# A shared network's input rows loaded a unit ahead, its down products two chunks behind

## The diff under test

The load of h2 is a function of its own, with a semaphore pair of its own; it is issued for unit u+2 where that of x1 is issued for unit u+1. The high split of h2 moves from after chunk 2 to after chunk 0, the low split to after chunk 1. Down products follow their chunk by two instead of one, and finish, with the copies of the weights beside it, moves from chunk 0 to chunk 2 of the next unit. In the middle stage and here, the separate semaphore steps of `stand_alone` between a wait and the instruction behind it are dropped.

```diff
+    LAG = 2
-        held = sem("p5_held")
-        in_done = [sem(f"p5_in{i}") for i in range(2)]
+        h2_in = [sem(f"p5_h2_in{i}") for i in range(2)]
+        x1_in = [sem(f"p5_x1_in{i}") for i in range(2)]
...
-            def load(u, slot):
+            def load_h2(u, slot):
                 sp.wait_ge(h2_done, u + 1)
+                sp.dma_start(h2[:, slot, :, :].rearrange("p c t -> p (c t)"), h2_dram[ds(u * P, P), :]) \
+                    .then_inc(h2_in[slot], 16)
+
+            def load_x1(u, slot):
                 sp.wait_ge(out_done, u + 1)
-                sp.dma_start(h2[:, slot, :, :].rearrange("p c t -> p (c t)"), h2_dram[ds(u * P, P), :]) \
-                    .then_inc(in_done[slot], 16)
                 sp.dma_start(x1[:, slot, :, :], x1_dram[ds(u * ST, ST), :].rearrange("(t p) d -> p t d", p=P)) \
-                    .then_inc(in_done[slot], 16)
+                    .then_inc(x1_in[slot], 16)
...
                     if not (last and slot):
-                        load(u + 1, 1 - slot)
+                        load_x1(u + 1, 1 - slot)
+                    if not last:
+                        load_h2(u + 2, slot)
                     sp.wait_ge(out_done, u + 1 + 2)
...
-            load(0, 0)
+            load_h2(0, 0)
+            load_h2(1, 1)
+            load_x1(0, 0)
...
             def gather(u, slot):
                 pool.wait_ge(got_used, u + 1)
-                stand_alone(pool, held)
                 pool.tensor_copy(at_now[:, slot, :].rearrange("p (i t) -> p i t", i=TOPK),
                                  made_at[:, ds(u * TOPK, TOPK), :]).then_inc(at_copied, 1)
                 pool.wait_ge(at_copied, u + 1)
-                stand_alone(pool, held)
...
-                    pool.wait_ge(in_done[slot], it * 32 + 32)
+                    pool.wait_ge(x1_in[slot], it * 16 + 16)
...
-                act.wait_ge(in_done[slot], turn_no * 32)
+                act.wait_ge(h2_in[slot], turn_no * 16)
...
-                        if i == 2 and not (last and slot):
+                        if i == 0 and not (last and slot):
                             high_rows(u + 1, 1 - slot, it + (1 + slot))
...
-                        if i == 0 and not (first and slot == 0):
+                        if i == LAG and not (first and slot == 0):
                             finish(u - 1, 1 - slot)
-                        if i == 0 and slot == 0:
+                        if i == LAG and slot == 0:
...
-                        if i == 2 and not (last and slot):
+                        if i == 1 and not (last and slot):
                             low_rows(u + 1, 1 - slot)
...
                         up(u, i, slot)
-                        if i > 0:
-                            down(u, i - 1, slot)
+                        if i >= LAG:
+                            down(u, i - LAG, slot)
                         elif not (first and slot == 0):
-                            down(u - 1, NC - 1, 1 - slot)
+                            down(u - 1, NC + i - LAG, 1 - slot)
...
-            down(NST - 1, NC - 1, 1)
+            for i in range(NC - LAG, NC):
+                down(NST - 1, i, 1)
```

More of the change, by code:

```diff
@@ L1238, in middle_stage @@
         ps_r, ps_all = ps_rank[:, 0:TPS, :], ps_rank[:, TPS, :]
-        held = sem("p3_held")
         consts = sem("p3_consts")
@@ L1429, in statistics @@
                 v.wait_ge(dve_own, u + 1)
-                stand_alone(v, held)
                 for t in range(TPS):
```

## What the kernel has to compute

```python
h = _layernorm(x) * (1 + cb) + sb                    # h2 in the kernel
# routed part: top 2 of 8 experts, weighted           # gathered and mixed
y = einsum('te,etd->td', combine, expert_out)
# shared network: 256 -> 704 -> 256
shared = (silu(h @ sw_gate) * (h @ sw_up)) @ sw_down
x = x + gb * (y + shared)                            # x is x1 in the kernel
```

## The kernel as it stood

| what | value |
| --- | --- |
| median of 3 runs | 3309.3 us (3305.76 to 3310.84) |
| profiled execution | 3308.82 us |
| its span | 3307.1 us |
| TensorE matmul busy, whole span | 2912.5 us (88%) |
| VectorE busy, whole span | 2518.0 us (76%) |
| TensorE in its last 20 us of the experts that were read (2800 to 2820) | 20.00 us busy at a granted clock of 1.00 |
| TensorE from 2956 to 2985, in the shared stage | 23.97 us of 29 busy at 0.98 |

### One profiled run, no edit

The page is one execution under the profiler, slowest core; times in us unless marked ns, Lnnn a source line. Parts: engine busy times, 40 slices in busy tenths (PEclk is TensorE's granted clock), DMA queues, the critical chain, the costliest instruction groups (busy, mean ns, idle before and its releaser), DMA issues. The chain is left out here.

```text
span 3307.1 us, 61435 instructions
## 1 busy us (share of the span) xinstructions
PE 2912.5 (88%) x22508; PEld 1616.0 (49%) x22508; DVE 2518.0 (76%) x4678; ACT 1588.5 (48%) x2160; POOL 884.5 (27%) x1100
## 2 busy tenths in 40 slices
PE   6885699999999999999999996873999999788888
PEld 3553133333333333333333325763888888677776
DVE  5885989888898888898888914664777777566665
ACT  2542166666676666666666782221444444111111
POOL 5773010111110111101111112664222222333332
PEclk8997699999999999999999997775999999899999
DMA  4776111122111212111221005664444455332332
GB/s 132 204 209 186 49 35 47 48 54 53 43 44 49 54 48 57 38 46 48 55 52 43 20 8 160 212 198 167 155 155 155 156 159 156 105 94 85 96 97 73
DMA packets 388533, 317.93 MB, mean 96 GB/s; under 512 B 112720, under 2 KB 374844, under 8 KB 388288
## 3 DMA queue, kind: packets, MB, share of 16 engines
q1 hardware_dynamic: 370752, 277.67, 29.4%
q0 software_dynamic: 12288, 33.57, 3.0%
q10 hardware_dynamic: 5248, 3.41, 0.4%
HBM read 196.89 MB, written 116.93 MB: 95 GB/s over the span
## 5 line engine op out<-in xcount | busy, mean ns | idle before, releaser
L903 ACT ACTIVATE probs<-ps_s 128x1024 f32<-128x1024 f32 (+3 forms) x1280 | 1077.9, 896 | 599.2 <-PE ps_s L1071 598.6
L926 DVE TENSOR_REDUCE piece_rest<-ps_m 128x1 f32<-128x512 f32 (+2 forms) x1260 | 748.8, 646 | 91.8 <-PE ps_m L1046 42.0
L1071 PE MATMUL ps_s<-q_st,k_st 50*128 50x512 bf16 (+7 forms) x5120 | 594.4, 346 | 19.0 <-ACT probs L903 15.2
L1086 PE MATMUL ps_o<-probs,vs 128*32 128x512 f32 (+3 forms) x5120 | 600.8, 541 | 4.3 <-POOL probs L883 1.2
L883 POOL TENSOR_SCALAR_AFFINE_SELECT probs<-probs 128x256 f32<-128x256 f32 x512 | 204.9, 406 | 1481.2 <-ACT probs L903 1476.0
L926 DVE TENSOR_REDUCE piece_late<-ps_m 128x1 f32<-128x512 f32 x900 | 548.8, 666 | 33.0 <-PE ps_m L1038 17.9
L1038 PE MATMUL ps_m<-k_st,q_st 48*128 48x512 bf16 (+3 forms) x2400 | 407.5, 353 | 65.8 <-DVE piece_rest L926 48.1
L1038 PEld LDWEIGHTS ps_m<-k_st,q_st 48*128 48x128 bf16 x2400 | 106.9, 93 | 651.8 <-DVE piece_rest L926 339.0
L1071 PEld LDWEIGHTS ps_s<-q_st,k_st 50*128 50x128 bf16 (+1 forms) x5120 | 224.1, 95 | 250.8 <-ACT probs L903 91.0
L1803 ACT ACTIVATE act_g<-ps_g 128x512 f32<-128x512 f32 x117 | 69.9, 597 | 279.5 <-PE ps_u L1895 279.5
L1840 DVE TENSOR_TENSOR hid_f<-act_g,ps_u 128x512 f32<-128x512 f32 x117 | 80.5, 688 | 126.8 <-ACT act_g L1803 126.8
(11 more groups left out here) (228 smaller groups left out, 5103.2 us busy)
## 6 DMA issues: line engine op xcount, KB each, us to landing
k_st<-qk_parts SPq DMA_DIRECT2D x768, 32.0 KB, 1.8
qk_parts<-parts SPq DMA_DIRECT2D x124, 192.0 KB, 2.9
q_st<-qk_parts SPq DMA_DIRECT2D x720, 32.0 KB, 1.8
x_r<-expert_rows SPq DMA_DIRECT2D x39, 512.0 KB, 4.6
expert_made<-made SPq DMA_DIRECT2D x39, 512.0 KB, 2.9
x_in<-in_L_attn_x_dram SPq DMA_DIRECT2D x32, 512.0 KB, 4.7
vs<-v_ones SPq DMA_DIRECT2D x64, 256.0 KB, 3.7
v_ones<-v_out SPq DMA_DIRECT2D x60, 256.0 KB, 4.7
```

The costliest lines, as they stand in the source:

```text
L903: act.activation(probs[:, u % PSLOTS, 2 * pair:2 * pair + 2, j * P:ST], ps_s[:, pair, :, j * P:ST], ACT.Exp, scale=SCALE).then_inc(exp_don ...
L926: v.tensor_reduce(dst, ps_m[:, bank, 0:n * w].rearrange("p (n w) -> p n w", n=n), AX.X, ALU.max) \
L1071: last = pe.matmul(ps_s[:, pair, z, j * P:ST], k_st[rows, slot, half, pair, kc * P:(kc + 1) * P], q_st[rows, slot, half, pair, qt * ST + j ...
L1086: last = pe.matmul(ps_o[h * VW:(h + 1) * VW, j * P:ST], vs[:, slot, kc, h * VW:(h + 1) * VW], probs[:, u % PSLOTS, h, j * P:ST], start=(kc ...
```

## Timing with the edit

New time over old: 0.9846, so faster.

The kernel after took 3259.91 us (3251.84 to 3264.57, 4 runs), the one before 3310.07 us in the same session; the ratio is 0.9846, 95% interval 0.9822 to 0.987. That is 1.5% faster, clear of the noise, and 3 us off the 3257 us forecast.

| stretch | before | after |
| --- | --- | --- |
| start to the first `rows` of the middle stage | 2029.9 us | 2029.4 us |
| first to last `rows` | 214.7 us | 230.0 us |
| last `rows` to the first split of the shared weights | 602.5 us | 605.9 us |
| that split to the last `y_out` (the shared stage) | 454.3 us | 389.1 us |
| last `y_out` to the end | 5.7 us | 5.7 us |

A forecast was written before the change was run, and what follows sets the result against it. TensorE was taken to bound the shared stage at 23.7 us a unit; 46.6 us idle plus 8 us lower clock gave 55, less some 3 us of stalls: 3309 - 52 = 3257 us, 8 times in 10 between 3245 and 3280.

The forecast's parts named there:

- its sum: Shared stage: 46.6 us of TensorE idle time plus 8 us of lower clock, so 55 us may go.
- priced at nothing: Middle stage: taking out the semaphore steps was expected to change the time by nothing.
- The bound: Shared stage: TensorE bounds each unit at 23.7 us; VectorE has only 20 us of work, so TensorE should run through.
- The 3 us of stalls: Shared stage: some 3 us of the gain expected back as short stalls, finish and mix standing in neighbouring chunks.
- the idle term: Shared stage: TensorE stood idle 46.6 us before the down products, nearly all for hid_low; this may go.
- The clock term: Shared stage: after the gaps the clock is lower, 0.96, 0.94 and 0.91 in three stretches, costing about 8 us.
- The cause of the waits: Shared stage: hid_low was late because ScalarE stood 81.8 us for the loads, with SiLU and VectorE queued behind.
- The rival named for the slower side: Shared stage: finish, mix and crowded DMA hold VectorE a chunk longer per unit; about 3325 us; slower given 0.03.

## Afterwards

### Why the prediction was right or wrong

The change made the kernel faster, 3310.07 to 3259.91 us, because the shared stage, from the first split of its weights to the last `y_out`, fell from 454.3 to 389.1 us: with h2 loaded a unit ahead and the hidden chunks given a second chunk of time, nearly all waiting of TensorE is gone. The forecast of 3257 us was close by luck: the gain in the shared stage came out 13 us larger than its sum, and the middle stage, priced at nothing, took back 10 to 15 us.

1. *The bound.* The prediction let TensorE bound the stage at 23.7 us a unit and run through. It does: a unit takes 23.60 us, with TensorE busy in all of it at a granted clock of 1.00. The 3 us of stalls expected back from finish and mix in neighbouring chunks did not come; TensorE's wait before the down products is 0.8 us in the whole stage.

2. *The size of the gain.* The sum had 46.6 us of idle time and 8 us of lower clock, 55 us. The stage gave 65.2 us, and both terms were too small. Each can be worked out from the starts of the stage's 2208 matmuls, against their spacing at full clock: twelve down products take 1.42 us, six gate or up products 1.39 or 1.36, 378 us for the stage. In the kernel before 55.0 us beyond that lie at its 44 gaps and 12.0 us between gaps, where matmuls follow each other more slowly; in the kernel after 1.1 and 0.7 us; the first and last 9 us of the stage are alike. So the idle term was 54 us and not 46.6. A down product is recorded as busy for 0.282 us, while twelve of them leave every 1.42 / 12 = 0.118 us; at every gap some 0.16 us of standing still counts as busy, for 44 gaps an estimate of 7 us. The clock term was 11 us and not 8: the sum took three stretches, 116 us in all, for the whole stage. The Trainium skill ("Perfetto Trace Analysis", Identifying the Most-Contended Engine) says that a matmul's busy time is a poor measure of how close a kernel is to roofline, because matmuls are pipelined. This trace agrees: matmuls count as busy for 398.1 us of the stage before, where 378 would do at full clock.

3. *The cause of the waits.* The prediction had hid_low, the low part of a hidden chunk, late because ScalarE stood 81.8 us for the loads. This was a part: 26.0 us of TensorE's waits stood right behind the split of the loaded h2, before the down products of chunk 3. With the loads early but the down products one chunk behind as before, these were gone and ScalarE waited for no load; yet the waits before chunk 4 grew from 16.6 to 32.7 us, and the stage took 443.5 us, only 10.8 us less. In 14 of the 16 units of that kernel one SiLU starts some 2.5 us late, 1.3 to 1.4 us after GpSimd's last gather. In the kernel before it was late too, in ten units, but VectorE was behind by then and took up its result later still. With the gathers replaced by a direct load of rows in order, the picking left out, the lateness was gone, the wait fell to 7.8 us and the stage to 404.1 us. The lag alone, with the loads as before, made the stage longer, 477.1 us, since finish and with it the loads come later. So neither part gives the gain alone. What the two do together the prediction did not name: finish comes two chunks later, the gathers behind it too, and in the kernel after no SiLU starts more than 0.35 us behind its product. That the gathers moved to a harmless moment was luck. The lag's slack itself is worth about 15 us by these runs: 404.1 us without it and without late SiLUs, 389.1 with it. The change also drops two semaphore steps before the gathers of the shared stage; no run took these apart.

4. *The middle stage.* The prediction priced the semaphore steps taken out there at nothing. This step failed. The stage became 15.3 us longer in the two profiles. With the four steps put back and the rest of the change kept, the kernel took 3250.07 us, 10 us less than with the change as made and 15 us less by the ratios to the kernel before in each session; with only those steps dropped from the kernel before, it took 3338.4 us, a ratio of 1.0075. One step matters most, that between the waits of the scatter, the eight indirect DMAs that store a unit's rows by expert, and the first of them: dropped alone the ratio is 1.0036, put back alone the kernel took 3249.85 us. Without it the eight scatters start 0.5 to 0.7 us sooner in all but the last unit, and ScalarE's second copy of h is often late. With all four steps dropped from the kernel before, this copy starts 0.8 to 2.2 us after the end of the first in nine units; TensorE waits 1.7 to 3.3 us for it, where 0.8 is usual, and in five of the nine its next sixteen products run at half clock, 3.58 us instead of 1.95. That the lateness follows from the indirect DMAs was shown in the shared stage by taking them away, with the small index copy ahead of them; in the middle stage it rests on the same interval, 1.4 to 1.6 us after the last one in all nine units. What holds ScalarE in that time no record shows, nor why half a microsecond decides it: beside the last scatter a copy also fell due in the kernel before, and started at once.

So 65.2 us were gained in the shared stage and 10 to 15 us of them given back by lines that seemed free. The rival named for the slower side, VectorE held a chunk longer by finish, mix and crowded DMA, did not occur: VectorE's 18.89 us fit in the 23.60 us of a unit.

### What to carry to other kernels

When an engine's wait names a producer that has several reasons to be late, taking away one reason may move little: ask which reason comes second before pricing the first at the whole wait. Price no edit at nothing because it removes an instruction: one step between a wait and a burst of work moved the burst by half a microsecond here, and the kernel by some 12 us. Cut the profile at the same instructions before and after, stage by stage, even when the total agrees with the forecast.

### What the runs showed of the hardware

- ScalarE started late behind a series of indirect DMAs on GpSimd, although its inputs were done: 1.3 to 1.6 us after the end of the last one, in nine units of the middle stage with its four semaphore steps dropped and in 14 units of the shared stage with the early load alone. Not every copy near the end of a series was held: in a unit of the kernel before, two copies from 2102.86 on ran without delay beside the last DMA, 2103.09 to 2104.05. What tells the two cases apart is open.
- TensorE's two levels show in one group: sixteen small products of the middle stage took 1.95 us at a granted clock of 1.00 and 3.58 us at 0.50, 2.4 and 1.2 GHz. The Trainium skill ("TensorE: Matmul & The Clock Gate", Part 1: The HAM clock gate) gives these two as the only levels; these windows agree.
- A cast of the hidden chunk on VectorE takes 0.43 us alone and 2.19 us beside `y_out`, the last sum on GpSimd, just after whose end it ends, in the kernel after:

```profile
3004.20 2.40 POOL L2064 TENSOR_TENSOR y_out<-gated,x 128x1024 f32<-128x1024 f32 x1 [10.03 <-issue]
...
3004.70 2.19 DVE L2133 CAST hid_high<-hid_f 128x512 fp32r<-128x512 f32 x1
```

The Trainium skill ("SBUF — State Buffer", Who interferes with whom) says that a cast on VectorE can take a pair of ports that it shares with GpSimd, and that the first to come keeps the pair for its whole instruction and blocks the other. The trace agrees, 3004.70 + 2.19 falling just after 3004.20 + 2.40.
